# Narrow cross-attentions with a 128-row key bias product; wide layers with context products one group later and half-width pairs

### What does this kernel compute?

```python
# wide cross-attention (rounds L1 and L2), 16 heads of 64
q = (x @ Wq).reshape(b, n, h, d).transpose(0, 2, 1, 3)
k = (context @ Wk).reshape(b, -1, h, d).transpose(0, 2, 1, 3)
v = (context @ Wv).reshape(b, -1, h, d).transpose(0, 2, 1, 3)
attn = softmax(einsum('bhid,bhjd->bhij', q, k) * scale)
out = einsum('bhij,bhjd->bhid', attn, v) ... @ Wo + bo
# narrow cross-attention (rounds L0 and L3), one head of 256, with biases
q, k, v = x1 @ Wq + bq, x2 @ Wk + bk, x2 @ Wv + bv
ctx = einsum('bqk,bke->bqe', softmax(q k^T * E ** -0.5), v)
```

### Which lines change?

Six edits. `NCR` and `ONES16` get 128 rows, DVE sets `NCR` to 0 first, and the bias product runs over 128 rows. In the wide layers all uses of a fetched group come two steps (one group) later, `heads` with them, and `keys` four steps later from hh = 2 on. Group 30 gets a buffer of its own in the two slots of the split key weights, group 31 takes `xn_both`; Wo is loaded at t = 61; the two slots are released later. `attend_low` does the z2 part first, with 64 columns of weights instead of 128: e = 0 writes output rows 0 to 63, e = 1 rows 64 to 127, in turn. `self16(0)` gets four `keep_clock` matmuls behind its first `turn`.

```diff
-        NCR, ONES16 = wh(8192, TOK, rows=slice(0, 33)), wh(8448, TOK, rows=slice(0, 33))
+        NCR, ONES16 = wh(8192, TOK), wh(8448, TOK)
         NKB = wv(9100, 2, 33)
...
                 return wv(8192, 2, 1024)
-            place = g % 3 if g < 30 else g - 29
+            u = "L1x_" if k == 0 else "L2x_"
+            if g == 30:
+                n = UIDX[u + "s1"] % NSLOT
+                return ring[:, n:n + 2, 0:1024]
+            place = g % 3 if g < 30 else 1
             if place == 1:
                 return xn_both[:, :].rearrange("p (j m) -> p j m", j=2)
-            u = "L1x_" if k == 0 else "L2x_"
             return unit(u + ("q" if place == 2 else "o"), 0, 2, 1024)
...
-            return 3 + 2 * j if hh == 1 else 8 * (hh - 1) + 2 * j
+            return 3 + 2 * j if hh == 1 else 8 * hh - 4 + 2 * j
...
                     sp.wait_ge(xa_q, 8 * k + 8)
-                if g >= 4:
-                    sp.wait_ge(xa_Z, 2 * (32 * k + g - (3 if g < 30 else 2)) + 2)
+                if g == 30:
+                    sp.wait_ge(xa_S, 64 * k + 56)
+                elif g >= 4:
+                    sp.wait_ge(xa_Z, 2 * (32 * k + g - 3) + 2)
                 sp.dma_start(turned_buffer(k, g), blocks_d[g % 2].rearrange("j to p q m -> (to p) j (q m)")) \
...
                         fetch_turned(k, t // 2)
-                    if t == 59:
+                    if t == 61:
                         sp.wait_ge(xa_Z, 2 * (32 * k + 27) + 2)
...
                 keys_high(0, 1)
-                for s in range(70):
+                for s in range(72):
                     if s < 64:
                         exp(s)
                         weights_high(s)
                     if s < 3:
                         scale_queries(2 * s + 2)
-                    if s >= 7 and s % 2 == 1:
-                        attended((s - 7) // 2)
+                    if s >= 9 and s % 2 == 1:
+                        attended((s - 9) // 2)
                     for hh in range(1, 8):
...
                     if c == 2:
-                        ACTE.copy(NCR, bank(2, TOK, rows=slice(0, 33))).then_inc(na_AH, 1)
+                        ACTE.copy(NCR[0:33], bank(2, TOK, rows=slice(0, 33))).then_inc(na_AH, 1)
                     elif k == 0:
...
                                 keys_low(hh, j)
-                    if s >= 15 and s % 8 == 7:
-                        heads(s // 8 - 1)
+                    if s >= 17 and s % 8 == 1:
+                        heads(s // 8 - 2)
+                heads(6)
...
                         DVE.memset(ONES16, 1.0)
+                        DVE.memset(NCR, 0.0)
                     dve.wait_ge(na_q, 2 * k + c + 1)
...
                     b = g % 8
-                    z1, z2 = bank(4 + g % 2, 256), bank(4 + g % 2, 256, at=256)
+                    z1 = bank(4 + g % 2, 256)
+                    for n in range(GROUP):
+                        for e in range(2):
+                            kt = b * KT + GROUP * e + n
+                            _, l_ = turned_weights(k, g, GROUP * e + n)
+                            PE.matmul(bank(4 + g % 2, 256, rows=half(e), at=256), CN[:, kt, 128 + D2 * e:128 + D2 * e + D2],
+                                      l_, start=False, stop=n == GROUP - 1, skip_group_check=True)
                     for n in range(KT):
                         kt = b * KT + n
                         hi = 0 if n < 4 else 256
                         _, l_ = turned_weights(k, g, n)
-                        PE.matmul(z1, CN[:, kt, hi:hi + 128], l_, start=False, stop=n == KT - 1)
-                        ins = PE.matmul(z2, CN[:, kt, 128:256], l_, start=False, stop=n == KT - 1,
-                                        skip_group_check=True)
+                        ins = PE.matmul(z1, CN[:, kt, hi:hi + 128], l_, start=False, stop=n == KT - 1)
                     ins.then_inc(xa_Z, 1)
...
                         queries(2 * s + 3)
-                    if s >= 5 and s % 2 == 1:
-                        attend_high((s - 5) // 2)
-                    if s >= 6 and s % 2 == 0:
-                        attend_low((s - 6) // 2)
+                    if s >= 7 and s % 2 == 1:
+                        attend_high((s - 7) // 2)
+                    if s >= 8 and s % 2 == 0:
+                        attend_low((s - 8) // 2)
                     for hh in range(1, 8):
...
                                     release(1)
-                    if s >= 14 and s % 8 == 6:
-                        if s == 14:
+                    if s >= 16 and s % 8 == 0:
+                        if s == 16:
                             loaded(f"{L}_v")
-                        heads(s // 8 - 1)
-                pe.wait_ge(xa_S, 64 * k + 64)
-                release(2)
+                        heads(s // 8 - 2)
+                attend_high(29)
+                attend_low(29)
                 loaded(f"{L}_o")
...
                 attend_low(30)
+                pe.wait_ge(xa_Z, 64 * k + 62)
+                release(2)
                 pe.wait_ge(xa_exp, 64 * k + 64)
...
                     turn(0)
+                    keep_clock(4, 4)
                     ready(0, 2, 2)
```

### What did one profiled run look like?

One profiled execution on the slowest core, in us unless ns is written; L12 is line 12 of the kernel. 1 busy time (PEld: TensorE's weight loads), 2 busy tenths in 40 slices (PEclk: granted clock), 3 DMA queues, 4 the chain that ended last, 5 costly groups with the idle time before them and its releaser, 6 DMA issues.

```text
span 1339.2 us, 22687 instructions
## 1 busy us (share of the span) xinstructions
PE 1257.0 (94%) x9152; PEld 848.8 (63%) x9152; DVE 919.4 (69%) x1693; ACT 617.0 (46%) x916; POOL 66.9 (5%) x88
## 2 busy tenths in 40 slices
PE   6888899899999999989898999999999999999897
PEld 4556596455555665768684466566655768998375
DVE  6756612788888988635535989888888357882556
ACT  6612311566566656413213666666665124652233
POOL 0000001000000000010001000000000001240100
PEclk9988999999999999999999999999999999999999
DMA  7210164366666667750210676767677724655000
GB/s 240 111 64 1 64 252 157 95 202 224 203 201 226 205 215 224 225 209 1 99 64 32 190 219 207 221 203 223 208 208 236 244 108 172 271 208 198 0 2 16
DMA packets 106072, 215.87 MB, mean 161 GB/s; under 512 B 10864, under 2 KB 76528, under 8 KB 98544
## 3 DMA queue, kind: packets, MB, share of 16 engines
q1 hardware_dynamic: 104816, 206.03, 47.2%
q0 software_dynamic: 1152, 8.39, 1.7%
HBM read 146.74 MB, written 67.63 MB: 160 GB/s over the span
## 4 chain that ended last, share of the span: by engine, by line
PE 64%; DVE 21%; DMA 7%; ACT 3%; issue 2%; POOL 2%; SPq 1%; DVEq 0%; POOLq 0%; ACTq 0%
PE ps L238 20%; PE ps L1903 4%; PE ps L1916 3%; PE ps L1904 3%; PE ps L1883 3%; PE ps L1905 3%; PE ps L1917 3%; PE ps L1884 3%; PE ps L1885 3%; PE ps L1886 3%; DMA ring<-blocks 2%; PE ps L1889 2%; PE ps L1847 2%; DMA blocks<-wk 2%; DMA xn_both<-blocks 2%
## 5 line engine op out<-in xcount | busy, mean ns | idle before, releaser
L634 ACT ACTIVATE wk<-ps,wk 128x1024 f32<-128x1024 f32 x128 | 142.8, 1116 | 191.8 <-DVE wk L1113 191.8
L1113 DVE TENSOR_REDUCE wk<-ps 128x1 f32<-128x1024 f32 x128 | 155.7, 1216 | 88.1 <-PE ps L1889 88.1
L643 ACT ACTIVATE wk<-wk 128x1024 f16<-128x1024 f32 x128 | 184.9, 1445 | 56.0 <-DVE wk L1120 51.5
L1126 DVE SCALAR_TENSOR_TENSOR wk<-wk 128x1024 f16<-128x1024 f32 x128 | 179.6, 1403 | 1.2 <-ACT wk L643 1.2
L1131 DVE STREAM_TRANSPOSE wk<-wk 128x1024 f32<-128x1024 f32 x128 | 156.9, 1226 | 0.1
L238 PE MATMUL ps<-wk,ring 128*128 128x128 f32 (+4 forms) x920 | 122.4, 290 | 5.1 <-DVE wk L1330 1.8
L238 PEld LDWEIGHTS ps<-wk,ring 128*128 128x128 f32 (+1 forms) x920 | 109.6, 193 | 14.1 <-issue 5.0
L238 PE MATMUL ps<-ring,wk 128*128 128x256 f32 (+2 forms) x456 | 99.7, 373 | 4.0 <-DVE wk L1273 1.4
L1883 PE MATMUL ps<-ctx_T,ring 128*128 128x512 f16 x256 | 97.2, 380 | 3.6 <-DVE ring L1109 3.0
L1886 PE MATMUL ps<-ctx_T,ring 128*128 128x512 f16 x256 | 96.9, 379 | 0.0
L1885 PE MATMUL ps<-ctx_T,ring 128*128 128x512 f16 x256 | 96.9, 379 | 0.0
(11 more groups left out here) (343 smaller groups left out, 2144.6 us busy)
## 6 DMA issues: line engine op xcount, KB each, us to landing
blocks<-wk SPq DMA_DIRECT2D x512, 128.0 KB, 3.4
ring<-blocks SPq DMA_DIRECT2D x40, 1024.0 KB, 5.6
ring<-units SPq DMA_DIRECT2D x34, 1024.0 KB, 6.3
xn_both<-blocks SPq DMA_DIRECT2D x22, 1024.0 KB, 5.5
ring<-experts SPq DMA_DIRECT2D x16, 1024.0 KB, 6.3
ring<-context SPq DMA_DIRECT2D x16, 384.0 KB, 3.9
wk<-context SPq DMA_DIRECT2D x16, 384.0 KB, 5.2
wk<-blocks SPq DMA_DIRECT2D x2, 1024.0 KB, 5.0
```

The costliest lines, as they stand in the source:

```text
L634: ACTE.activation(blocks, bank(2 * (t % 2), 2, 4, 128), ACT.Exp, bias=WNM[:, t % 4:t % 4 + 1], accum_out=WRS[:, t % 4:t % 4 + 1]).then_inc ...
L643: ACTE.activation(weight_halves(t)[0], WXP[:, t % 2, :], ACT.Identity, scale=WRI[:, t % 4:t % 4 + 1]).then_inc(xa_PH, 1)
L1113: DVE.tensor_reduce(WNM[:, t % 4:t % 4 + 1], bank(2 * (t % 2), 1024), X, ALU.max, negate=True).then_inc(xa_max, 1)
L1126: DVE.scalar_tensor_tensor(low, WXP[:, t % 2, :], WRI[:, t % 4:t % 4 + 1], high, ALU.mult, ALU.subtract).then_inc(xa_PL, 1)
```

### How long did it take before?

| | us |
|---|---|
| median of 3 runs (lowest, highest) | 1347.96 (1343.58, 1350.49) |
| profiled execution, whole time | 1341.01 |
| profiled execution, span of its instructions | 1339.2 |
| PE busy in the span | 1257.0 (94%) |
| DVE busy | 919.4 (69%) |
| ACT busy | 617.0 (46%) |
| chain that ended last, on PE / DVE / DMA | 64% / 21% / 7% of the span |

### What happened to the run time?

Faster: a run takes 1.4% less time than it did.

| | before | after |
|---|---|---|
| median of 4 runs each on one chip, us (lowest, highest) | 1349.02 (1343.58, 1350.49) | 1328.53 (1326.49, 1331.14) |
| ratio, 95% interval | | 0.986 [0.982, 0.989] |
| profiled execution, its span | 1341.01, 1339.2 | 1330.26, 1328.5 |
| the two wide layers in that profile (from the first instruction of their layer norm's scaling on DVE to the next layer's) | 717.8 | 704.0 |

The forecast was 1324 us, with 1317 to 1331 as its own range, and 1312 to 1342 as the whole. The time is 20.5 us lower, 4.5 us above the forecast.

A forecast was written before the change was run, and what follows sets the result against it. PE was taken to bound the wide layers, with DVE covered. Terms -22.2 + 0.9 - 1.3 - 1.4 = -24.0 us gave 1317 on the profiled 1341.0, 1324 as median; own range 1317 to 1331, whole range 1312 to 1342.

The forecast's parts named there:

- Half-width pairs: Wide layers, `attend_low`: four pairs replace eight z2 matmuls, saving 0.36 us a group over 64 groups; term -22.2 us.
- Rival 4: Half-width pairs don't run side by side: 1353 us, or 1404 if each also waits for its weights; chance 0.07.
- Rival 3: PE's saving becomes a wait for DVE or ACT, idle time at the scores: 1346 us; chance 0.06.
- One group later: Wide layers, shifted attention: fetch waits removed, idle time added at starts and ends; term +0.9 us, bounds -5 to +8.
- fetch waits: Middle of the wide layers: PE's waits for fetched weights go, -12.5 us.
- starts: Start of each wide layer: `keys(1, 1)` waits for DVE's `keys_low(1, 0)`, 3.8 us idle; +7.6 us for two.
- ends: End of each wide layer: PE waits 2.9 us for Wo ahead of `out(0)`; +5.8 us for two.
- Rival 1: Layer ends: Wo's load takes twice 7.7 us, sharing DMA engines with a fetch and stores; 1339 us, chance 0.14.
- Rival 2: The shift is free: Wo lands in time and the starts fit; 1318 us, chance 0.13.
- chain to Wo: Layer end: scores of t = 60, DVE, SP's fetch and Wo's landing take 17.1 us against 14.2 of PE work.
- Narrow layers: Score halves with a 128-row bias product: 0.21 us saved a half, three tiles count; term -1.3 us, between 0 and -3.4.
- Filler: First self-attention: four matmuls fill a PE gap to hold the clock; half of 2.8 us taken, term -1.4.

The follow-up runs named there:

- e7_same_half: Changed kernel with all eight half-width matmuls of a group sent to the same column half; 1.0062 of the kernel before, wide layers 727.1 us.
- e0_before: The kernel before, unchanged, run and profiled a second time; ratio 1.0006, wide layers 719.4 us.
- e8_after: The changed kernel, unaltered, run and profiled a second time; 0.985 of the kernel before, wide layers 707.0 us.
- e5_half: Changed kernel with attention one step later instead of two, Wo's load back at t = 59, `keys` moved too; 0.9859 of the kernel before.
- e9_half_fixed: e5_half with DVE copying the heads of the last group but one ahead of the last low weights; 1318.23 us, 0.9801 of the kernel before.
- e10_fill: Changed kernel with sixteen dummy matmuls of 512 columns ahead of head group 1's second key product; 0.9881 of the kernel before.
- e6_tail: Changed kernel with `heads(6)`, `attend_high(30)` and `attend_low(30)` moved ahead of the first projection; 0.9861 of the kernel before.
- e1_pairs: Kernel before with the half-width pairs of the new `attend_low` alone; ratio 0.9959, wide layers 708.2 us.

### Why was the prediction right, and where it was not?

**Half-width pairs: right.** 0.335 us a group were measured, 0.36 predicted: -21.4 us for -22.2. Rival 4 is out: eight took 0.56 us here, and 1.00 in e7_same_half, where nothing can run beside. On the price that the Trainium skill puts on a load by its columns (TensorE: Matmul & The Clock Gate, LDWEIGHTS), loads and streams adding up to 0.22 a pair would have given 0.9 us for the four; 0.56 with a change of shape were measured, so they don't add up. The estimate of 53 ns that the prediction works out from this price in the Trainium skill (same section) for a load of 64 columns is not borne out either: its records last 0.107 us on the mean in the profile after, and the narrow pairs' 0.110 in the one before, where it could have been read. Rival 3 is out too: DVE still waited 54.0 us for PE's scores in the whole span (88.1 before).

**One group later: the waits right, one term missing.** The fetch waits went as predicted, 12.5 us. The starts have 8.0 us of idle time for the 7.6 predicted. The ends have 2.7 (1.10 at `heads(6)` and 1.61 at `out(0)`) and 2.0 for twice 2.9; the second one had no wait for Wo. Rival 1 fails: Wo took 7.7 and 7.8 us to land, as before. Rival 2 fails: the shift is not free. What the step left out is what follows a wait: PE at the lower clock of 1.2 GHz. The prediction has no term for it. Summing PE's times from start to start by line, before and after, the 128-row matmuls of the scores, `keys` and `attend_high` are 2.0 us longer in each layer, with as many instructions; `heads(6)` at the second end is 1.4 longer. The second layer's `queries` are 1.7 longer, but the change doesn't touch them and e0_before has the same fall there, so that is chance and not the change's.

| wide layers, both, us | predicted | measured in the two profiles |
|---|---|---|
| pairs | -22.2 | -21.4 |
| fetch waits | -12.5 | -12.5 |
| idle at the starts | +7.6 | +8.0 |
| idle at the ends | +5.8 | +4.7 |
| lower clock behind them | 0 | 4.0 + 1.4 |
| lower clock at the second layer's queries (by chance) | 0 | +1.7 |
| sum | -21.3 | -14.1 (from the layers' lengths: -13.8) |

So the sentence that the forecast is wrong if the wide layers get less than 17 us shorter came true, by 3 us (by 1.5 without the chance fall, and by 6 with the profile of e8_after): the time lies in the forecast's own range, and the working behind it lacked a term of 5 us. With the measured sizes in place, and the narrow and filler terms as predicted, the sum is -18.5 and not -24.0 us. The medians differ by 20.5, with an interval from 14.6 to 24.1, and by 17.4 in e8_after. These don't part the two sums, so that the time came within 4.5 us of the forecast does not confirm the working, and is in part luck.

**What the working did not say** is that its two large terms depend on each other. Their sum is that of the change, where both are made; neither holds alone. -22.2 for the pairs holds only where the fetch waits cannot grow. Alone the pairs gave -0.4% and the shift +0.4%. "The shift moves waits more than it removes them" was right of the kernel before and wrong of the kernel with pairs, whose 22.6 us of waits it removes.

**The ends' cause was half seen.** The chain to Wo was followed through SP; the other chain, stores to ACT's last weights to whatever is queued behind them on ACT and DVE, was not. In the profile after it is already behind the waits at `heads(6)`: ACT's last weights wait 0.73 and 1.65 us for stores, and the copy that `heads(6)` needs stands behind them. e5_half and e9_half_fixed show that it sets the end as soon as Wo comes earlier.

**Narrow layers.** A half takes 1.30 us as predicted. Two of the three tiles counted lie in the second layer, and it is 0.9 us shorter (53.48 to 52.59), as predicted. The first is 2.9 shorter, but at a granted clock of 1.00 instead of 0.95. Over all profiles it took 65.6 to 67.9 us without this edit and 64.9 to 67.3 with it, so the 0.4 us predicted there are neither shown nor refuted.

**Filler: not settled.** -1.4 was predicted; the first self-attention took 61.6 before and 64.5 after. Over all profiles it took 61.6 to 64.7 us in the four without the filler (mean 63.9) and 59.6 to 64.7 in the ten with it (mean 63.3). The clock fell somewhere in it every time, at changing places.

### What carries over to other kernels?

A faster engine arrives earlier at the transfers it already waited for: price a speedup and the slack that goes with it together, as one term, and try first the slack that the longest wait asks for (2.5 us here: one step of 4.7 us removed nearly all fetch waits). Where a chain of waits ends in an in-order queue, look for an instruction in it whose data have long been there; moving that copy made the wide layers 15 us shorter. And price a new wait of PE with the slow stretch behind it.

### What did the runs show of the hardware?

- Matmuls of two column halves overlap whether they are issued in turn (0.56 us for eight, with a change of shape) or four and four (0.59, with starts in pairs 13 to 18 ns apart); in one half they take 1.00.
- Behind all twelve waits of 4.0 us at the starts (in six runs) the granted clock fell to 0.50 for a while, and about 2 us were lost at each start of the profile after; dummy matmuls in the wait kept it at 1.00 (e10_fill). Shorter waits went either way: it fell behind 2.02 us in the profile after, 2.63 in e8_after and 3.41 in e6_tail, and stayed at 1.00 behind 2.53 in e1_pairs and 2.95 in e6_tail.
